# Gate stages of a conv and attention hybrid: transposes from the image, an interleaved gate network, attention weights loaded earlier

### Which function is being tuned?

```python
t = _to_tokens(x)                                   # (2, 1024, 512)
t = t + _L1_attn_ref(_ln_t(t), ...)

def _L1_attn_ref(x, ...):                           # x is already a layernorm of t
    x0 = x
    xn = layernorm(x, ln_in_g, ln_in_b)             # a second layernorm
    Q, K, V = (heads(Wq), heads(Wk), heads(Wv))     # xn @ W.T, 8 heads of 64
    attn = jnp.einsum('bhqd,bhkd->bhqk', Q, K) * SCALE
    attn = softmax(where(mask[None], attn, -inf))
    out = attn @ V
    out = out @ Wo.T
    T_logits = jnp.tanh(xn @ T_w1.T + T_b1) @ T_w2.T + T_b2
    T = jax.nn.softmax(T_logits, axis=1)            # over the 1024 tokens
    out = out * T
    return layernorm(out + x0, ln_out_g, ln_out_b)
```

### What does the change do?

ScalarE's staging copy into XS is gone; TensorE turns tiles of X directly, into four PSUM buffers instead of two. Each tile of a block waits for that block's residual only. The turning of XH2 uses waits for each tile instead of each pair. The first 8 tiles are turned ahead of the gate network, and 4 more within each of its blocks 0 and 1. The loops are written out. The masks and the first WA load are issued right behind the load of the gate's weights. ScalarE's Exp of the gate moves behind the first two projected copies, and VectorE's copy IDB moves ahead of the gate's softmax.

```diff
@@ SyncE
             sp.dma_start(TW1, A["T_w1"].rearrange("(k p) o -> p k o", p=P)).then_inc(s_c_in, 16)
+            sp.dma_start(WA.rearrange("p w k o -> p (w k o)"), A["qkv_a"][0]).then_inc(s_wa_in, 16)
+            for w, (hp, hh) in enumerate(((1, 0), (1, 1), (2, 0))):
+                sp.dma_start(MASK[:, w, :], A["masks"][hp, :, hh * STRIP + PIX - P - 256:hh * STRIP + PIX + 256]).then_inc(s_mask_in, 16)
...
-            for w, (hp, hh) in enumerate(((1, 0), (1, 1), (2, 0))):
-                sp.dma_start(MASK[:, w, :], A["masks"][hp, :, hh * STRIP + PIX - P - 256:hh * STRIP + PIX + 256]).then_inc(s_mask_in, 16)
-            for u in range(UNITS):
-                if u:
-                    sp.wait_ge(s_pr_mm, 3 * u)
+            for u in range(1, UNITS):
+                sp.wait_ge(s_pr_mm, 3 * u)
                 sp.dma_start(WA.rearrange("p w k o -> p (w k o)"), A["qkv_a"][u % PAIRS]).then_inc(s_wa_in, 16)
@@ ScalarE
-            act.wait_ge(s_x2_done, 16 + 1)
-            def stage(i, k):
-                nc.scalar.copy(XS[:, k], X[:, :, bass.ds(i * P, P)]).then_inc(s_xs_ready, 1)
...
+            for i in range(TILES):
+                act.wait_ge(s_ts_mm, i + 1)
+                nc.scalar.copy(T[:, i, :], ps[:, i % 4, :]).then_inc(s_tt_done, 1)
+
+            def normalised_turned(i):
+
+                act.wait_ge(s_xt2_mm, i + 1 + 1)
+                for c in range(CC):
+                    nc.scalar.activation(XNT[:, c, i * P:(i + 1) * P], ps[:, i % 2, c * P:(c + 1) * P], ACT.Identity,
+                                         bias=v("in_b")[:, c:c + 1], scale=v("in_g")[:, c:c + 1]).then_inc(s_xnt_done, 1)
+
+            for i in range(8):
+                normalised_turned(i)
+            for k in range(NBLK):
                 for o in range(CC):
                     act.wait_ge(s_th_mm, k * CC + (o + 1))
                     nc.scalar.activation(TH[:, o, :], ps[:, 2 + o, :], ACT.Tanh, bias=v("T_b1")[:, o:o + 1]).then_inc(s_th_out, 1)
+                for i in range(4 * k + 8, min(4 * k + 12, TILES)):
+                    normalised_turned(i)
                 act.wait_ge(s_tl_mm, k + 1 + 1)
-                nc.scalar.copy(TL[:, bass.ds(k * 4, 4)], ps[:, 6, 0:4]).then_inc(s_tl_done, 1)
-            act.wait_ge(s_trs_done, 1)
-            nc.scalar.activation(TRE[0:BATCH, :], TR[0:BATCH, :], ACT.Exp, accum_out=sc[0:BATCH, 65:66]).then_inc(s_tre_done, 1)
+                nc.scalar.copy(TL[:, 4 * k:4 * k + 4], ps[:, 6, 0:4]).then_inc(s_tl_done, 1)
...
             projected(0, 0)
             projected(0, 1)
+            act.wait_ge(s_trs_done, 1)
+            nc.scalar.activation(TRE[0:BATCH, :], TR[0:BATCH, :], ACT.Exp, accum_out=sc[0:BATCH, 65:66]).then_inc(s_tre_done, 1)
@@ VectorE
+            nc.vector.tensor_copy(IDB, ident[:, :]).then_inc(s_idb_ready, 1)
             dve.wait_ge(s_tr_in, 16)
...
-            nc.vector.tensor_copy(IDB, ident[:, :]).then_inc(s_idb_ready, 1)
@@ TensorE
-            with pe.Fori(0, TILES // 2) as it:
-                for k in range(2):
-                    pe.wait_ge(s_xs_ready, it * 2 + (k + 1))
-                    for c in range(CC):
-                        ins = nc.tensor.transpose(ps[:, k, c * P:(c + 1) * P], XS[:, k, c, :], ident[:, :])
-                    ins.then_inc(s_ts_mm, 1)
...
+            for i in range(TILES):
+                pe.wait_ge(s_x2_done, CC * (i // 4 + 1) + 1)
+                if i >= 4:
+                    pe.wait_ge(s_tt_done, i - 3)
+                for c in range(CC):
+                    ins = nc.tensor.transpose(ps[:, i % 4, c * P:(c + 1) * P], X[:, c, i * P:(i + 1) * P], ident[:, :])
+                ins.then_inc(s_ts_mm, 1)
+
+            def turn_normalised(i):
+
+                pe.wait_ge(s_xh_ready, i + 1)
+                if i >= 2:
+                    pe.wait_ge(s_xnt_done, CC * (i - 1) + 1)
+                for c in range(CC):
+                    ins = nc.tensor.transpose(ps[:, i % 2, c * P:(c + 1) * P], XH2[:, i % 2, c * P:(c + 1) * P], ident[:, :])
+                ins.then_inc(s_xt2_mm, 1)
+
+            for i in range(8):
+                turn_normalised(i)
             pe.wait_ge(s_c_in, 16)
-            pe.wait_ge(s_xnt_done, TILES * CC + 1)
-            with pe.Fori(0, NBLK) as k:
+            for k in range(NBLK):
+                pe.wait_ge(s_xnt_done, 4 * CC * (k + 1) + 1)
                 for o in range(CC):
                     for c in range(CC):
-                        ins = mm(ps[:, 2 + o, :], TW1[:, c, o * P:(o + 1) * P], XNT[:, c, bass.ds(k * BLK, BLK)], start=(c == 0), stop=(c == CC - 1))
+                        ins = mm(ps[:, 2 + o, :], TW1[:, c, o * P:(o + 1) * P], XNT[:, c, k * BLK:(k + 1) * BLK], start=(c == 0), stop=(c == CC - 1))
                     ins.then_inc(s_th_mm, 1)
+                for i in range(4 * k + 8, min(4 * k + 12, TILES)):
+                    turn_normalised(i)
                 pe.wait_ge(s_th_out, k * CC + CC)
```

More of the change, by code:

```diff
@@ L259, in build @@
         XNT = at(16384, 8192).rearrange("p (c t) -> p c t", c=CC)
-        XS = at(24576, 1024).rearrange("p (u c t) -> p u c t", u=2, c=CC)
         XH = at(0, 8192).rearrange("p (t c) -> p t c", t=TILES)
@@ L416, in build @@
         s_xn2_ready = sem("xn2_ready")
-        s_xs_ready = sem("xs_ready")
         s_ts_mm = sem("ts_mm")
@@ L850, in _ @@
                 nc.scalar.activation(HF, ps[:, n % 4, :], ACT.Gelu, bias=v("mlp_b1")[:, n % HC:n % HC + 1]).then_inc(s_hf_done, 1)
-            act.wait_ge(s_x2_done, 16 + 1)
-            def stage(i, k):
-                nc.scalar.copy(XS[:, k], X[:, :, bass.ds(i * P, P)]).then_inc(s_xs_ready, 1)
-            def move(it, last=False):
-                for k in range(2):
[L858 to L872, removed]
-                    for c in range(CC):
[L874 to L878, removed]
+            for i in range(TILES):
[9 more added lines that the diff above has]
+            for k in range(NBLK):
                 for o in range(CC):
```

### Where does the old version spend its time?

The page is one execution under the profiler, slowest core; times in us unless marked ns, Lnnn a source line. Parts: engine busy times, 40 slices in busy tenths (PEclk is TensorE's granted clock), DMA queues, the critical chain, the costliest instruction groups (busy, mean ns, idle before and its releaser), DMA issues.

```text
span 4876.5 us, 70133 instructions
## 1 busy us (share of the span) xinstructions
PE 4270.8 (88%) x22978; PEld 2584.4 (53%) x22984; DVE 3571.9 (73%) x7669; ACT 2699.9 (55%) x3597; POOL 801.6 (16%) x389
## 2 busy tenths in 40 slices
PE   7999999999999999999979967789856777777783
PEld 3555555555555555555548844445424555555563
DVE  6888888888888888888652340434375999999997
ACT  3777777777777777777511122233312655655564
POOL 1222222222222222222210000000010221222122
PEclk9999999999999999999989987999977877877776
DMA  1000000000000000000300000000100000000000
GB/s 44 3 2 2 2 3 2 3 2 3 2 3 2 3 2 3 2 3 2 114 0 1 1 9 0 24 14 14 54 0 20 5 2 4 4 2 4 4 4 5
DMA packets 39953, 45.68 MB, mean 9 GB/s; under 512 B 20152, under 2 KB 29371, under 8 KB 38591
## 3 DMA queue, kind: packets, MB, share of 16 engines
q1 hardware_dynamic: 39152, 43.90, 2.9%
q10 hardware_dynamic: 720, 0.68, 0.0%
HBM read 35.76 MB, written 8.80 MB: 9 GB/s over the span
## 4 chain that ended last, share of the span: by engine, by line
PE 66%; issue 23%; DVE 4%; POOL 3%; ACT 3%; DMA 1%; DVEq 0%; ACTq 0%; SPq 0%; POOLq 0%
PE psum L1696 13%; PE psum L1707 10%; PE psum L1698 10%; PE psum L1697 10%; PE psum L1876 4%; PE psum L1682 3%; POOL late L710 3%; PE psum L1797 2%; PE psum L1796 2%; PE psum L1798 2%; PE psum L1909 2%; PE psum L1853 1%; PE psum L1790 1%; PE psum L1923 1%; PE psum L1939 1%
## 5 line engine op out<-in xcount | busy, mean ns | idle before, releaser
L1186 DVE SCALAR_TENSOR_TENSOR h_parts<-psum,h_parts 128x1024 fp32r<-128x1024 f32 x1024 | 1206.2, 1220 | 338.7 <-ACT h_parts L786 338.7
L786 ACT ACTIVATE h_parts<-psum 128x1024 fp32r<-128x1024 f32 x1024 | 995.0, 1024 | 550.7 <-PE psum L1682 550.6
L1696 PE MATMUL psum<-h_parts,w_parts 128*128 128x512 f32 x2044 | 899.3, 440 | 2.5 <-DVE h_parts L1186 2.5
L1698 PE MATMUL psum<-h_parts,w_parts 128*128 128x512 f32 x2044 | 808.8, 396 | 0.0
L1697 PE MATMUL psum<-h_parts,w_parts 128*128 128x512 f32 x2044 | 800.3, 392 | 0.0
L665 POOL TENSOR_TENSOR arena<-arena 128x1024 bf16<-128x1024 bf16 x256 | 489.2, 1911 | 1831.9 <-PE psum L1682 1180.2
L1193 DVE TENSOR_SCALAR arena<-psum,vec 128x512 f32<-128x512 f32 x1024 | 740.6, 750 | 0.4
L1696 PEld LDWEIGHTS psum<-h_parts,w_parts 128*128 128x128 f32 x2044 | 381.8, 187 | 612.2 <-issue 450.8
L792 ACT ACTIVATE arena<-psum,vec 128x512 f32<-128x512 f32 x1024 | 699.4, 691 | 5.9 <-PE psum L1698 2.7
L1707 PE MATMUL psum<-arena 128*32 128x512 f32 x4096 | 545.5, 605 | 0.9 <-ACT arena L792 0.9
L1698 PEld LDWEIGHTS psum<-h_parts,w_parts 128*128 128x128 f32 x2044 | 383.4, 188 | 89.9
(11 more groups left out here) (294 smaller groups left out, 5577.9 us busy)
## 6 DMA issues: line engine op xcount, KB each, us to landing
arena<-feature_parts SPq DMA_DIRECT2D x512, 2.2 KB
arena<-in_mlp_w SPq DMA_DIRECT2D x2, 4096.0 KB, 13.1
arena<-in_qkv_a SPq DMA_DIRECT2D x8, 768.0 KB, 4.2
arena<-in_x SPq DMA_DIRECT2D x4, 1024.0 KB, 9.9
position_bias<-arena SPq DMA_DIRECT2D x256, 16.0 KB
arena<-position_bias SPq DMA_DIRECT2D x8, 512.0 KB, 4.2
arena<-in_f_q_w SPq DMA_DIRECT2D x1, 4096.0 KB
out_x<-arena SPq DMA_DIRECT2D x16, 256.0 KB, 2.3
```

The costliest lines, as they stand in the source:

```text
L786: nc.scalar.activation(h1[:, g % 2, 0, two, :], ps[:, two, :], ACT.Relu).then_inc(s_hi_done, 1)
L1186: nc.vector.scalar_tensor_tensor(h1[:, g % 2, 1, two, :], ps[:, two, :], 0.0, h1[:, g % 2, 0, two, :].bitcast(F32), ALU.max, ALU.subtract) ...
L1696: mm(z, w1p[:, 0, :], hi, start=True, stop=False)
L1698: mm(z, w1p[:, 1, :], hi, start=False, stop=True).then_inc(s_z2_done, 1)
```

### How long did it take before?

| what | value |
|---|---|
| measured time, median of 3 runs | 4878.61 us (4874.37 to 4890.3) |
| the profiled execution: its time, and its span | 4878.3 us, 4876.5 us |
| whole span, busy | PE 88%, DVE 73%, ACT 55%, POOL 16% |
| 2800 to 2850 us (end of the MLP) | PE busy 50.00 us of 50, granted clock 1.00 |
| 2900 to 2950 us (second normalisation) | PE 14.85, DVE 23.30, ACT 20.36, clock 0.50 |
| 2950 to 3000 us (gate network) | PE 45.73, DVE 0.00, ACT 9.42, clock 0.87 |
| 3000 to 3050 us (gate network, then softmax) | PE 34.16, DVE 1.20, ACT 6.42, clock 0.78 |
| SyncE: logits stored / read back | issued at 3036.18 / 3047.13 |
| ACT: Exp of the gate's softmax | starts at 3051.56, 1.06 us |
| SyncE: masks / WA | issued at 3055.50 / 3057.67 |

### Faster or slower?

Faster: a run takes 0.97% less time than it did.

The changed kernel takes 4833.53 us (4832.63 to 4834.03, 4 runs); beside it the kernel before took 4879.41 us. The ratio is 0.9903, 95% interval 0.9886 to 0.992: faster by about 46 us. The profiled execution has a span of 4832.2 us. A later comparison of the same kernel gave 0.9896 (0.9881 to 0.9912).

What follows compares the result with a forecast made beforehand. The stretch between MLP and attention was taken as a serial chain, one engine working at a time. Gains of about 5.3, 24 and 30 us, together 59, took 4878.6 to about 4820 us, range 4807 to 4835.

Steps and rivals of the forecast that it cites:

- Transposes straight from the image save about 5.3 us of VectorE's waiting: Between MLP and attention: VectorE's statistics start right after the residual at 2866.53, not 2872.17; gain about 5.3 us.
- Waiting for each tile leaves ScalarE's 2.91 us of the 4.22 us for a pair: Turning normalised tiles: a pair cost 2.91 + 1.31 = 4.22 us; with per-tile waits only ScalarE's 2.91 remains.
- The gate network with its tiles takes 93.5 us, a gain of 24: From 2918.70 to the last logits copy, 117.5 us before: 11.3 + 4 x 18.4 + 2 x 3.3 + 2 = 93.5.
- The start: Before the gate network's first matmul: tile turning takes about 1.9 + 3 x 2.91 + 0.6 = 11.3 us.
- The four blocks: Gate network: 18.4 us each (groups 13.8, tanh 0.7, logits 3.9), plus 2 x 3.3 for tiles and 2 for cold clock.
- the loop's turnaround: Gate network: loop overhead in each block, left out of the 18.4 us a block was forecast to take.
- a low clock at the start: Gate network: TensorE's cold clock at the start, booked at 2 us in the 93.5 us sum.
- The 3.3 us that tiles hold TensorE: Gate network blocks 0 and 1: two tiles on ScalarE hold TensorE some 3.3 us in each block.
- Interleaving the tiles with the blocks: Tiles turned within gate network blocks 0 and 1, booked at 2 x 3.3 us in the sum.
- Projections and scores take 15.2 us from the last logits, a gain of 30: Last logits copy to first scores, 45.2 us before: with weights and masks in place, 0.3 + 13.8 + 1.1 = 15.2.
- The gate's Exp hides: Start of attention: the gate's Exp, ready 15.4 us after the logits, hides under scores and maxima.
- The slow end, that TensorE is never granted 2.4 GHz here: Network's 55 us and projections' 14 us of matmuls double, about 4889 us; strongest way to end slower; slower given 0.02.

### Why the forecast held for the loads and the waits, and came out 13 us too low by the clock

The forecast was 4820 us, 59 us faster; measured were 4833.5 us, 46 us faster and near the upper end of the range of 4807 to 4835.

The main cause of the measured gain is that the masks and the first attention weights are loaded while the gate is computed, and no longer after the gate's softmax, with ScalarE's Exp of the gate moved behind the first projected copies. In the trace before, TensorE waits 27.71 us for these weights; after, it waits for none, and the projections start 0.25 us after the last logits copy. Put into the kernel before by itself, this part gave a ratio of 0.9948 (0.9931 to 0.9964), 25 us, and started the first scores 27.8 us earlier. Taken out of the changed kernel, it brought a wait of 28.06 us back and the ratio went from 0.990 to 0.9951. DMA: Bandwidth & Descriptors in the Trainium skill (Rules for kernel authors) advises to issue a DMA early, compute, and wait late; the two traces agree, with 27.71 us of waiting before and none after.

Point by point:

- *Transposes straight from the image save about 5.3 us of VectorE's waiting.* Held: VectorE no longer idles 5.64 us ahead of its statistics, and the tile-by-tile normalising starts 5.2 us earlier (6.0 in a second trace). This part had no run of its own; it is read from the traces.
- *Waiting for each tile leaves ScalarE's 2.91 us of the 4.22 us for a pair.* Right in kind: a pair takes 3.10 us. With the wait for pairs put back alone (all 16 tiles ahead of the network in both) a pair took 4.17 us, and the stretch up to the last logits 113.6 instead of 105.4 us.
- *The gate network with its tiles takes 93.5 us, a gain of 24.* This step failed: it took 103.9 us, a gain of 13.5, and in a second trace of the same kernel the gain was 11.3. The start was estimated well (11.3 us, measured 11.9). The four blocks were put at 4 x 18.4 + 2 x 3.3 + 2 = 82.2 us and took 25.92 + 25.94 + 19.99 + 20.05 = 91.9. About half of the 9.7 us is one misreading. The forecast took the 1.7 us between 20.1 and 18.4 for the loop's turnaround, which writing the loop out would remove, and put only 2 us, once, for a low clock at the start. It is TensorE's clock, in every block. In the trace before, a block already starts at a granted clock of 0.68 over 5.00 us (a mix of 1.2 and 2.4 GHz), and the next groups, at 1.00, take 3.43 us each; after, with no loop, a block still needs 5.3 us and more to its first tanh, and the blocks without tiles take 20.0 us, as before. The other half lies in the two blocks with tiles, which are 5.9 us longer than the others and not 3.3. The 3.3 us that tiles hold TensorE were right (logits start 4.1 us after the last tanh begins instead of 0.7). But the 16 one-column products behind the tiles ran at 0.58 and 0.66 and took 5.96 and 5.31 us instead of 3.73, and the first group of block 1 took 1 us more than that of the others.
- *Interleaving the tiles with the blocks.* The forecast booked 2 x 3.3 us for these eight tiles, which outside the network would be 4 x 2.91 = 11.6 us, so it counted on a gain of 5 us. There is none that can be measured: with all 16 tiles ahead of the network the ratio was 0.9897, and the changed kernel's were 0.9903 and 0.9896.
- *Projections and scores take 15.2 us from the last logits, a gain of 30.* It took 16.9 and 18.1 us in the two traces, a gain of 28.4 and 27.1. The matmuls take 15.7 and 16.9 us, not 13.8: they too start at the lower clock, which the forecast had thought gone once the wait was gone.
- *The gate's Exp hides.* Held: VectorE's maxima begin 3.3 us after the scores start, 1.2 us later than before, because the gate's softmax ends at 3037.67; yet the first copy of turned probabilities stands 15.19 us after the scores before and after.
- *The slow end, that TensorE is never granted 2.4 GHz here.* Not met: three of four groups in every block run at 1.00. But the part of that risk that did come true, a fall at every start, belonged in the sum.

What the sum becomes: 5.2 + 13.5 + 28.4 = 47.1 us to the first scores. Of the 13.5, 2.0 are luck of the one execution: the last block's one-column products took 5.76 us in the trace before, 3.73 in this one, and 5.60 in the second trace of the changed kernel, where the sum is 6.0 + 11.3 + 27.1 = 44.5 us. The rest of the first profiled span was 2.8 us longer than before, which gives the 44.3 us by which the spans differ; in the second it was 3.1 us shorter. It varied from 1791 to 1798 us over eight traces in which nothing there was changed, and by 5.9 us between the two of the same kernel.

### What carries over to other kernels?

When the engines work in turn, look first for a wait on a transfer that only stands behind a chain in the issuing queue: reading where it is issued was enough here to size the gain to about a tenth (30 us forecast, 28.4 and 27.1 measured). A wait shared by two buffers made two engines alternate; one wait for each buffer let them overlap (4.17 and 3.10 us a pair). A few microseconds more in a block's first matmuls than in the others should be compared with the granted clock of just that window before they are booked to a loop, because writing the loop out did not remove them here.

### What did the runs show of the hardware that was not expected?

- Writing out the loops of TensorE and ScalarE gained next to nothing in the network: the logits copies lie 20.12 us apart with the loops, and 19.99 and 20.05 us without.
- TensorE's clock can fall within or right behind a tail of small products although TensorE counts as busy. In the first block of the changed kernel TensorE was busy 5.80 of 5.80 us with them, at a granted clock of 0.58; there the products stand behind tile transposes with pauses (busy 1.93 of 4.10 us). In the last block of the second trace, with no tiles ahead, it was busy 5.60 of 5.80 us at 0.64. A block behind such products needs 5.2 to 6.4 us to its first tanh in the traces of the two kernels, where 3.72 us is what it takes at the full clock. With a quarter of the products one block in three kept the full clock and took 13.98 us for its matmuls instead of 15.68, so a block's start has no fixed cost; that the products are the cause is likely, and not shown.
- Where it falls changes from one execution to the next: the same products took 3.73 us in the last block of one trace (1.00) and 5.60 us in that of another (0.64). TensorE: Matmul & The Clock Gate in the Trainium skill (Part 1: The HAM clock gate) says that the effective clock is either 1.2 or 2.4 GHz and that the cold stretch varies from run to run. These traces agree: read half a microsecond at a time, the clock in the changed kernel is 1.00 up to 2946.0 us, 0.50 from 2946.5 to 2956.0 and 1.00 from 2956.5, with a mixture only in the two half microseconds in which it changes.
- What is left open: with a quarter of the products, the projections start at the lower clock behind a wait of 0.25 us, and block 3, which starts behind the same four products, does not. No run here tells these apart.
